# Two attentions with 16-wide heads: the weighting of the values two steps behind the scores instead of one, at another place of the step

## The chip, the core and the metric

The kernel runs as one program on one core of a Trainium2 chip. The metric is the device time of one execution in microseconds (us). Before the change three timed executions took 5182.06, 5189.7 and 5198.95 us; their median is 5189.7 us. One further execution was profiled, and all rows below come from it.

## What is computed

The program is a two-layer decoder on x of shape (8, 512, 256) with a context of (8, 1024, 256): a state-space block, a cross attention, a low-rank feed-forward, a self attention, a latent cross attention and a ternary feed-forward. The change touches the two attentions with 16 heads of width 16. Cut to what matters, each computes

```python
# cross attention: q from x (512 rows), k and v from the context (1024 rows)
logits  = einsum('bhqd,bhkd->bhqk', qh, kh) * (1 / sqrt(16))
weights = softmax(logits, axis=-1)
out     = einsum('bhqk,bhkd->bhqd', weights, vh)
x       = x + (out.reshape(b, 512, 256) @ wo.T + bo)
# self attention: the same with q, k, v from x, here 512 keys, and fc_w, fc_b
```

## The kernel before

One function, `attention`, does both; its tiles are called ca_... (with cl_... for the loaded operands) for the cross attention with 1024 keys and aa_... (al_...) for the self attention with 512 keys. The work is cut into 32 **units**: a batch and a group of four heads (`GH = 4`). A unit has `KT` **steps**, one for each 128 keys: eight in the first attention, four in the second. Every engine runs its own loop over units and steps in the written order, and semaphores hold an engine until its operands are there. No scheduler reorders anything.

In a step TensorE issues four **scores** (128 keys by 512 queries each, L1776). Heads 0 and 2 use the lower half of the array's rows, heads 1 and 3 the upper half, so two of them can run side by side. ScalarE takes the exponential of each score tile (L1871) and writes it to `pr`. The **weighting** (L1785) multiplies the four exponentials of a step with the values and adds them up in `o_ps`; it is four matmuls side by side in column groups, in float32 and so in two passes (x8 in the trace).

The softmax needs the maximum of each row before. TensorE computes the logits once more, the other way round, as **max pairs** (L1769, two matmuls side by side for two heads) into `m_ps`, and VectorE reduces each pair to maxima (L1909). This runs some pairs ahead of the scores, in the unit after the present one. The negated maxima go by DMA into a row of `qs`, so that the scores come out shifted.

Behind a unit's last step its output is normalised: ScalarE copies `o_ps` to `ot` (L1860, `keep_output`), TensorE **turns** it with four transposes (L1794), VectorE divides by the sums (L1926, L1930), after every second unit TensorE **turns back** (L1801), and TensorE **projects** (L1809); VectorE adds the projection to x (L1937). These stand in fixed steps: the projection in step 0 (`OUT`), the turn in step 2 (`TURN`), the turn back in step 3 (`BACK`) of even units.

What sets the order around the change:

- Scores share three banks, `S_BANKS = 3`, taken in turn. A score waits until the exponential of the score three before it is done (`score_bank`). A turn back takes one of these turns too.
- Max pairs, turns and projections share two tiles of `m_ps` in turn (`max_banks`). Each waits for the reader of the one two before it.
- `pr` holds the exponentials of two steps. ScalarE waits with a step until the weighting of two steps before is done (`pv_done`).
- `pairs_of` says where the max pairs of a step stand: `early` behind the second score, `late` ahead of the fourth, `behind` behind the weighting. In steps 0 and 2 with two pairs the second one is `behind`.

In step kt TensorE's order is: scores 0 and 1, early pair, turn or projection, score 2, late pair, score 3, weighting of the step before, trailing pairs.

SyncE loads the operands of later units; before it loads those for three units on it waits until the last weighting of the unit before is done (`pv_done`, KT times the unit).

Of the kernel before, what the change touches and what calls it, by code (L numbers as in the profile page):

```python
# [10 lines left out]
ACT = mybir.ActivationFunctionType  # L11
AX = mybir.AxisListType

P = 128
B, T, D = 8, 512, 256
# [15 lines left out]
GROUPS = 4  # L31
GH = HEADS // GROUPS
# [4 lines left out]
SLOTS = len(QPART)  # L37
# [1578 lines left out]
def attention(nc, io, g, semctx, tag, keys, loads, bo, bv, beside=None):  # L1616
# [6 lines left out]
    KT = keys // P  # L1623
# [3 lines left out]
    UNITS = B * GROUPS  # L1627
    S_BANKS = 3


    AHEAD, FIRST = 6, 3
    OUT, TURN, BACK = 0, 2, 3
    PAIRS = {8: (2, 2, 2, 2, 2, 2, 2, 2), 4: (1, 3, 1, 3)}[KT]
    CATCH_UP = {8: (1, 1, 1, 0, 0, 0, 0, 0), 4: (1, 0, 2, 0)}[KT]
# [4 lines left out]
    def after(unit, kt):  # L1639

        if kt == TURN and unit > 0:
            yield "turn", unit - 1
        if kt == BACK and unit > 0 and unit % 2 == 0:
            yield "back", unit // 2 - 1
        if kt == OUT and unit > GROUPS:
            yield "project", unit - GROUPS - 1

    def pairs_of(unit, kt):

        if unit == 0:  # L1650
            first = MP + FIRST + sum(PAIRS[:kt]) + sum(CATCH_UP[:kt])
            pairs = list(range(first, first + PAIRS[kt] + CATCH_UP[kt]))
            return pairs[0:1], pairs[1:2], pairs[2:]
        first = MP * (unit + 1) + AHEAD + sum(PAIRS[:kt])
        pairs = [j for j in range(first, first + PAIRS[kt]) if j < MP * UNITS]
        if PAIRS[kt] == 1:
            return [], pairs, []
        if PAIRS[kt] == 2 and kt in (OUT, TURN):
            return pairs[0:1], [], pairs[1:2]
        return pairs[0:1], pairs[1:2], pairs[2:]  # L1660

    s_turns, m_turns = Turns(S_BANKS), Turns(2)
# [20 lines left out]
    with ExitStack() as ctx:  # L1683
        pool_ = Pools(nc, ctx, tag)
        w_o, qs, ks, vs = loads.w_o, loads.qs, loads.ks, loads.vs
        pr = pool_.sb("pr", [P, 4, 2, T])
        mx = pool_.sb("mx", [P, 2, NT, GH, HALVES])
        neg = pool_.sb("neg", [P, NT, 32])
        turned_neg = pool_.sb("turned_neg", [P, 32, NT])
# [7 lines left out]
        s_ps = pool_.ps("s_ps", [P, S_BANKS, T])  # L1697
        o_ps = pool_.ps("o_ps", [P, T])
# [16 lines left out]
        with nc.Block() as block:  # L1715
# [21 lines left out]
            def _(pe):  # L1737
                def score_bank(kind, n):

                    before, i = s_turns.before(kind, n)  # L1740
                    if before == "tile":
                        pe.wait_ge(p_done, i + 1)
                    elif before == "back":
                        pe.wait_ge(on_t_done, i + 1)
                    return s_ps[:, s_turns.bank(kind, n), :]
# [14 lines left out]
                def max_pair(j):  # L1760

                    unit, y = j // MP, j % MP
                    u, r, qt, half = unit % GROUPS, y // (NT * HALVES), y // HALVES % NT, y % HALVES
                    if y == 0:
                        pe.wait_ge(keys_loaded[u], KEY_LOADS * (unit // GROUPS + 1))
                    out = max_banks("max", j)
                    for i in range(2):
                        rows = slice(64 * i, 64 * i + STACK)
                        last = pe.matmul(out[:, i, :], qs[rows, u, r, qt:T:NT], ks[rows, u, r, half * T:(half + 1) * T],  # L1769
                                         start=True, stop=True)  # L1770
                    last.then_inc(m_ready, 1)

                def scores(unit, u, kt, h):
                    rows, r = slice(64 * (h % 2), 64 * (h % 2) + STACK + 1), h // 2
                    out = score_bank("tile", GH * (unit * KT + kt) + h)
                    pe.matmul(out, ks[rows, u, r, kt * P:(kt + 1) * P], qs[rows, u, r, :], start=True, stop=True).then_inc(s_ready, 1)  # L1776

                def weigh(unit, u, kt):

                    if kt == 0:  # L1780
                        pe.wait_ge(ot_done, unit)
                        pe.wait_ge(values_loaded[u], VALUE_LOADS * (unit // GROUPS + 1))
                    pe.wait_ge(p_done, GH * (unit * KT + kt + 1))
                    for h in range(GH):
                        last = pe.matmul(o_ps[32 * h:32 * h + 32, :], vs[:, u, kt, h, :], pr[:, 2 * (kt % 2) + h // 2, h % 2, :],  # L1785
                                         start=(kt == 0), stop=(kt == KT - 1))
                    last.then_inc(pv_done, 1)

                def turn(unit):

                    pe.wait_ge(ot_done, unit + 1)
                    out = max_banks("turn", unit)
                    for qt in range(NT):
                        last = pe.transpose(out[:, 0, qt * P:(qt + 1) * P], ot[:, qt * P:(qt + 1) * P], g.ident[:, :])  # L1794
                    last.then_inc(turned, 1)
# [22 lines left out]
                for k in range(KD):  # L1818
                    last = pe.matmul(out[:, 0, 0:D], bv_wide[:, k, :], w_o[:, k, :], start=(k == 0), stop=(k == KD - 1))
                last.then_inc(bias_step, 1)  # L1820
                pe.wait_ge(ones_loaded, 32)
                for unit in range(UNITS):
                    u = unit % GROUPS
                    pe.wait_ge(shift_done, 64 * (unit + 1))
                    for kt in range(KT):
                        early, late, behind = pairs_of(unit, kt)
                        scores(unit, u, kt, 0)
                        scores(unit, u, kt, 1)
                        for j in early:
                            max_pair(j)  # L1830
                        for kind, n in after(unit, kt):
                            if kind == "turn":
                                turn(n)
                            elif kind == "back":
                                turn_back(n)
                            else:
                                project(n)
                        scores(unit, u, kt, 2)
                        for j in late:
                            max_pair(j)  # L1840
                        scores(unit, u, kt, 3)
                        if kt > 0:
                            weigh(unit, u, kt - 1)
                        elif unit > 0:
                            weigh(unit - 1, (u - 1) % GROUPS, KT - 1)
                        for j in behind:
                            max_pair(j)
                weigh(UNITS - 1, GROUPS - 1, KT - 1)
                turn(UNITS - 1)
                turn_back(UNITS // 2 - 1)  # L1850
                for n in range(UNITS - GROUPS - 1, UNITS):
# [2 lines left out]
            @block.scalar  # L1854
            def _(act):
                def keep_output(unit):

                    act.wait_ge(pv_done, KT * (unit + 1))
                    act.wait_ge(turned, unit)
                    act.activation(ot[:, :], o_ps[:, :], ACT.Copy).then_inc(ot_done, 1)  # L1860

                def keep_back(pair):
                    act.wait_ge(back, pair + 1)
                    if pair >= 2 * KD:
                        act.wait_ge(proj_ready, NT * (pair // KD - 1))
                    act.activation(on_t[:, pair // KD % 2, pair % KD, :], s_ps[:, s_turns.bank("back", pair), :], ACT.Copy).then_inc(on_t_done, 1)

                def weight(unit, kt, h):
                    n = GH * (unit * KT + kt) + h
                    act.wait_ge(s_ready, n + 1)  # L1870
                    act.activation(pr[:, 2 * (kt % 2) + h // 2, h % 2, :], s_ps[:, s_turns.bank("tile", n), :], ACT.Exp,  # L1871
                                   scale=scale).then_inc(p_done, 1)

                act.wait_ge(neg_turned, 1)
                shift_row(act, 0, 1)
                for unit in range(UNITS):
                    for kt in range(KT):
                        if kt == 1 and unit > 0:
                            keep_output(unit - 1)
                        if unit * KT + kt > 1:  # L1880

                            act.wait_ge(pv_done, unit * KT + kt - 1)
                        weight(unit, kt, 0)
                        weight(unit, kt, 1)
                        for kind, n in after(unit, kt):
                            if kind == "back":
                                keep_back(n)
                        weight(unit, kt, 2)
                        weight(unit, kt, 3)
                keep_output(UNITS - 1)  # L1890
                keep_back(UNITS // 2 - 1)
# [1624 lines left out]
```

## Time and profile before

| | |
|---|---|
| median of three timed executions | 5189.7 us |
| lowest, highest | 5182.06, 5198.95 us |
| span of the profiled execution | 5187.8 us |
| TensorE busy over the span | 4826.5 us, 93% |
| VectorE busy | 3645.6 us, 70% |
| ScalarE busy | 2944.7 us, 57% |
| first attention, first to last score | 987.5 to 1755.4 us |
| second attention, first to last score | 2104.4 to 2531.0 us |

The page gives the profiled execution's time as its span, from the first to the last instruction; no other time of it is on record. In a row of a timeline the first number is the start, the second the duration, both in us, then engine, line, operation, what it writes and reads, and how many instructions were merged into the row. An idle time in brackets names what ended it. TensorE's weight loads are an engine of their own there (PEld). The ends of matmuls are modelled, so distances are best taken from start to start.

### The profile page before, as it was taken

How to read it: one execution, taken by the hardware profiler on the slowest of the kernel's cores; microseconds unless marked ns; L12 is line 12 of the kernel's file. 1: busy time of each engine (PE TensorE's matmuls, PEld its weight loads, DVE VectorE, ACT ScalarE, POOL GpSimd, SP SyncE). 2: the span in 40 equal slices, each digit the busy share in tenths (PEclk: the TensorE clock that was granted, in tenths of full speed). 3: DMA queues.
4: the chain of work that ended last, by engine and by line, in shares of the span. 5: the costliest groups of instructions: out<-in, count | busy, mean ns of one | idle time of the engine just before them, and what ended most of it. 6: DMA issues, size and time to landing. Idle time of an engine off the chain costs nothing. (4 is left out here: it accounts for less than half of the span.)

```text
span 5187.8 us, 71148 instructions
## 1 busy us (share of the span) xinstructions
PE 4826.5 (93%) x23995; PEld 2643.1 (51%) x24010; DVE 3645.6 (70%) x6559; ACT 2944.7 (57%) x6256; POOL 2639.4 (51%) x1567
## 2 busy tenths in 40 slices
PE   6899997899999898899879999999999999999976
PEld 5555555344444487344445555555555555555533
DVE  8666666788888587788656666666676666666658
ACT  5677773477777654567534444444544444454457
POOL 5555554200000251530147878777787878777740
PEclk9999998799999999799989999999999999999989
DMA  6566667432222005432454333333334333343300
GB/s 219 194 232 239 232 231 237 133 88 71 74 74 69 12 1 184 124 92 82 155 142 98 80 95 88 88 90 85 96 80 98 86 90 90 86 97 78 90 17 29
DMA packets 344186, 576.28 MB, mean 111 GB/s; under 512 B 49120, under 2 KB 142368, under 8 KB 342800
## 3 DMA queue, kind: packets, MB, share of 16 engines
q1 hardware_dynamic: 341616, 567.53, 38.1%
q8 instruction: 193, 3.16, 0.3%
q10 hardware_dynamic: 2208, 4.20, 0.2%
q14 instruction: 169, 1.38, 0.1%
HBM read 335.54 MB, written 201.85 MB: 104 GB/s over the span
## 5 line engine op out<-in xcount | busy, mean ns | idle before, releaser
L3005 POOL TENSOR_TENSOR la_acc<-la_acc,la_pr 128x1024 f32<-128x1024 f32 x704 | 1696.6, 2410 | 491.9 <-ACT la_pr L2964 456.5
L2964 ACT ACTIVATE la_pr<-la_s_ps 128x512 f32<-128x512 f32 x1536 | 794.1, 603 | 972.4 <-PE la_s_ps L2813 970.3
L2820 PE MATMUL la_o_ps<-la_pr,lw_vf 128*64 128x512 f32 x3072 | 743.9, 605 | 0.0
L2812 PE MATMUL la_s_ps<-la_q_hl,lw_k_hh 128*128 128x512 f32 x1536 | 691.8, 450 | 1.8 <-ACT la_q_hs L2940 1.4
L1909 DVE TENSOR_REDUCE ca_mx<-ca_m_ps 128x2 f32<-128x1024 f32 x512 | 600.7, 1217 | 118.5 <-PE ca_m_ps L1769 118.5
L1871 ACT ACTIVATE ca_pr<-ca_s_ps 128x512 f32<-128x512 f32 x1024 | 542.0, 600 | 205.4 <-PE ca_s_ps L1776 202.1
L3026 DVE TENSOR_REDUCE la_mx<-la_m_ps 128x2 f32<-128x1024 f32 x384 | 462.9, 1205 | 212.0 <-PE la_m_ps L2795 203.8
L2813 PE MATMUL la_s_ps<-la_q_hs,lw_k_l 65*128 65x512 f32 x1536 | 608.3, 396 | 0.0
L3026 DVE TENSOR_REDUCE la_mx<-la_misc 128x2 f32<-128x1024 f32 x384 | 465.8, 1213 | 1.3 <-PE la_misc L2795 1.3
L2812 PEld LDWEIGHTS la_s_ps<-la_q_hl,lw_k_hh 128*128 128x128 f32 x1536 | 290.0, 189 | 243.2 <-ACT la_pr L2964 103.8
L2820 PEld LDWEIGHTS la_o_ps<-la_pr,lw_vf 128*64 128x64 f32 x3072 | 186.3, 136 | 346.4 <-issue 227.8
L1909 DVE TENSOR_REDUCE aa_mx<-aa_m_ps 128x2 f32<-128x1024 f32 x256 | 306.2, 1215 | 70.5 <-PE aa_m_ps L1769 67.3
L1871 ACT ACTIVATE aa_pr<-aa_s_ps 128x512 f32<-128x512 f32 x512 | 275.3, 602 | 121.7 <-PE aa_s_ps L1776 121.7
L1776 PE MATMUL ca_s_ps<-cl_qs,cl_ks 49*128 49x512 f32 x1024 | 324.9, 465 | 9.5 <-ACT ca_pr L1871 6.3
L2813 PEld LDWEIGHTS la_s_ps<-la_q_hs,lw_k_l 65*128 65x128 f32 x1536 | 292.3, 190 | 36.6
L3038 DVE RECIPROCAL la_rden<-la_den 128x128 f32<-128x128 f32 x256 | 241.1, 944 | 88.7 <-ACT la_den L2950 88.7
L2363 POOL MEMSET ff_zeros<- 128x4 f32 x1 | 0.1, 102 | 595.8 <-POOLq L3402 595.8
L3050 DVE TENSOR_TENSOR g_x<-g_x,la_misc 128x512 f32<-128x512 f32 x128 | 88.1, 688 | 302.0 <-PE la_misc L2839 302.0
L1769 PE MATMUL ca_m_ps<-cl_ks,cl_qs 48*128 48x512 f32 x1024 | 253.9, 492 | 41.2 <-DVE ca_mx L1909 35.3
L1785 PE MATMUL ca_o_ps<-ca_pr,cl_vs 128*32 128x512 f32 x2048 | 276.2, 612 | 0.0
L3021 DVE TENSOR_TENSOR la_q_hl<-la_misc,la_q_hl 64x512 fp32r<-64x512 f32 x128 | 88.1, 689 | 242.5 <-ACT la_q_hl L2930 240.4
L1776 PEld LDWEIGHTS ca_s_ps<-cl_qs,cl_ks 49*128 49x128 f32 x1024 | 135.5, 190 | 233.5 <-ACT ca_pr L1871 190.1
(414 smaller groups left out, 8980.3 us busy)
## 6 DMA issues: line engine op xcount, KB each, us to landing
lw_k_hh<-scratch_k_high SPq DMA_DIRECT2D x128, 512.0 KB, 6.5
scratch_k_high<-sc_k_high SPq DMA_DIRECT2D x128, 256.0 KB, 2.6
scratch_k_low<-sc_k_low SPq DMA_DIRECT2D x128, 256.0 KB, 2.8
lw_w_parts<-scratch_w_parts SPq DMA_DIRECT2D x64, 512.0 KB, 6.1
lw_k_l<-scratch_k_low SPq DMA_DIRECT2D x64, 512.0 KB, 8.4
lw_vf<-scratch_xv SPq DMA_DIRECT2D x64, 512.0 KB, 4.1
cl_ks<-scratch_k_rows SPq DMA_DIRECT2D x384, 64.0 KB, 2.8
scratch_vaug<-sc_v SPq DMA_DIRECT2D x16, 1024.0 KB, 4.4
```

What stands on the lines that cost most here:

```text
L1769: last = pe.matmul(out[:, i, :], qs[rows, u, r, qt:T:NT], ks[rows, u, r, half * T:(half + 1) * T], start=True, stop=True)
L1776: pe.matmul(out, ks[rows, u, r, kt * P:(kt + 1) * P], qs[rows, u, r, :], start=True, stop=True).then_inc(s_ready, 1)
L1785: last = pe.matmul(o_ps[32 * h:32 * h + 32, :], vs[:, u, kt, h, :], pr[:, 2 * (kt % 2) + h // 2, h % 2, :], start=(kt == 0), stop=(kt == K ...
L1871: act.activation(pr[:, 2 * (kt % 2) + h // 2, h % 2, :], s_ps[:, s_turns.bank("tile", n), :], ACT.Exp, scale=scale).then_inc(p_done, 1)
L1909: dve.tensor_reduce(mx[:, unit % 2, qt, r:GH:2, half], m_ps[:, m_turns.bank("max", j), :, :], AX.X, ALU.max).then_inc(m_reduced, 1)
L2812: pe.matmul(s_ps[:, bank, :], k_hh[:, par, h, keys], q_hl[:, par, h, :], start=True, stop=False)
L2813: pe.matmul(s_ps[:, bank, :], k_l1[:, par, h, keys], q_hs[:, par, h, :], start=False, stop=True).then_inc(s_ready, 1)
L2820: last = pe.matmul(o_ps[XD * h:XD * h + XD, :], vf[:, par, st, XD * h:XD * h + XD], pr[:, st % LAG, h, :], start=(st == 0), stop=(st == XT ...
L2964: act.activation(pr[:, st % LAG, h, :], s_ps[:, (2 * st + h) % 3, :], ACT.Exp, scale=scale).then_inc(p_done, 1)
L3005: pool.tensor_tensor(total, total, exps, ALU.add).then_inc(acc_done, 1)
L3026: dve.tensor_reduce(mx[:, qt, :, c], pair_banks(i)[:, :, :], AX.X, ALU.max).then_inc(m_reduced, 1)
L3038: dve.reciprocal(rden[:, part], den[:, part]).then_inc(rden_done, 1)
```

## The change

The weighting runs `LAG = 2` steps behind the scores instead of one, and `pr` has `SLOTS = 3` slots instead of two. In a step with neither turn, turn back nor projection it stands ahead of the third score; in a step with one of them it stands behind the third score, ahead of the late pair. The rule of `pairs_of` that put the second pair of steps 0 and 2 behind the weighting is gone: it is now `late` in every step with two pairs. ScalarE waits for the weighting of three steps before, and copies the finished output behind the first two exponentials of step 1 instead of ahead of them.

```diff
+    LAG, SLOTS = 2, 3
...
-        if PAIRS[kt] == 2 and kt in (OUT, TURN):
-            return pairs[0:1], [], pairs[1:2]
...
-        pr = pool_.sb("pr", [P, 4, 2, T])
+        pr = pool_.sb("pr", [P, SLOTS, 2, 2, T])
...
+                        step = unit * KT + kt
+                        if others:
+                            scores(unit, u, kt, 2)
+                        if step >= LAG:
+                            weigh(step - LAG)
+                        if not others:
+                            scores(unit, u, kt, 2)
                         for j in late:
                             max_pair(j)
                         scores(unit, u, kt, 3)
-                        if kt > 0:
-                            weigh(unit, u, kt - 1)
-                        elif unit > 0:
-                            weigh(unit - 1, (u - 1) % GROUPS, KT - 1)
                         for j in behind:
                             max_pair(j)
...
-                        if kt == 1 and unit > 0:
-                            keep_output(unit - 1)
-                        if unit * KT + kt > 1:
+                        if unit * KT + kt >= SLOTS:
-                            act.wait_ge(pv_done, unit * KT + kt - 1)
+                            act.wait_ge(pv_done, unit * KT + kt - SLOTS + 1)
                         weight(unit, kt, 0)
                         weight(unit, kt, 1)
+                        if kt == LAG - 1 and unit > 0:
+                            keep_output(unit - 1)
```

On TensorE, in plain steps of the first attention (steps 4 to 7 of a unit), before: the row of L1776 x2 is scores 0 and 1, L1769 x2 a max pair, L1785 x4 the weighting.

```order
L1776 MATMUL ca_s_ps<-cl_qs,cl_ks 128x512 x2
L1769 MATMUL ca_m_ps<-cl_ks,cl_qs 128x512 x2
L1776 MATMUL ca_s_ps<-cl_qs,cl_ks 128x512
L1769 MATMUL ca_m_ps<-cl_ks,cl_qs 128x512 x2
L1776 MATMUL ca_s_ps<-cl_qs,cl_ks 128x512
L1785 MATMUL ca_o_ps<-ca_pr,cl_vs 32x512 x4
```

The same steps with the change, where the scores are L1775, the max pairs L1768 and the weighting L1786; a row of x3 is the fourth score of one step and scores 0 and 1 of the next:

```order
L1775 MATMUL ca_s_ps<-cl_qs,cl_ks 128x512 x3
L1768 MATMUL ca_m_ps<-cl_ks,cl_qs 128x512 x2
L1786 MATMUL ca_o_ps<-ca_pr,cl_vs 32x512 x4
L1775 MATMUL ca_s_ps<-cl_qs,cl_ks 128x512
L1768 MATMUL ca_m_ps<-cl_ks,cl_qs 128x512 x2
```

The weighting has moved from behind the fourth score to between the first max pair and the third score, and the second pair and the fourth score now run into the next step's scores.

On TensorE, in step 0 of a unit with its projection (L1809) and in step 1 behind it, before:

```order
L1776 MATMUL ca_s_ps<-cl_qs,cl_ks 128x512 x2
L1769 MATMUL ca_m_ps<-cl_ks,cl_qs 128x512 x2
L1809 MATMUL ca_m_ps<-cl_w_o,ca_on_t 128x256 x2
L1776 MATMUL ca_s_ps<-cl_qs,cl_ks 128x512 x2
L1785 MATMUL ca_o_ps<-ca_pr,cl_vs 32x512 x4
L1769 MATMUL ca_m_ps<-cl_ks,cl_qs 128x512 x2
L1776 MATMUL ca_s_ps<-cl_qs,cl_ks 128x512 x2
L1769 MATMUL ca_m_ps<-cl_ks,cl_qs 128x512 x2
```

The same two steps with the change, the projection at L1810:

```order
L1775 MATMUL ca_s_ps<-cl_qs,cl_ks 128x512 x3
L1768 MATMUL ca_m_ps<-cl_ks,cl_qs 128x512 x2
L1810 MATMUL ca_m_ps<-cl_w_o,ca_on_t 128x256 x2
L1775 MATMUL ca_s_ps<-cl_qs,cl_ks 128x512
L1786 MATMUL ca_o_ps<-ca_pr,cl_vs 32x512 x4
L1768 MATMUL ca_m_ps<-cl_ks,cl_qs 128x512 x2
L1775 MATMUL ca_s_ps<-cl_qs,cl_ks 128x512 x3
L1768 MATMUL ca_m_ps<-cl_ks,cl_qs 128x512 x2
L1786 MATMUL ca_o_ps<-ca_pr,cl_vs 32x512 x4
```

The fourth score has moved from ahead of the weighting to behind it and behind the second max pair, and step 1 reaches its own weighting one max pair and one score earlier than it did.

## Rows read from the trace of the kernel before

**Rows 1.** Head of the page.

```profile
span 5187.8 us, 71148 instructions
```

**Rows 2.** Busy time by stretch: window, length, each engine's busy time, PEclk, DMA.

```profile
1300.00:1400.00 100.00, 95.86 (x581) 44.10 (x580) 84.41 (x88) 73.82 (x141) 0.00 (x0) 1.00 0.28 75
...
2300.00:2400.00 100.00, 97.30 (x561) 44.95 (x556) 83.25 (x100) 70.43 (x133) 30.76 (x13) 1.00 0.32 93
```

**Rows 3.** Waits, first attention: who waited for whom, total, times, longest.

```profile
ACT ca_pr L1871 <- PE ca_s_ps L1776: 202.1, 329, 2.5
PEld ca_s_ps L1776 <- ACT ca_pr L1871: 190.1, 350, 1.0
```

**Rows 4.** Timeline of TensorE, one plain step, first attention.

```profile
1319.68 0.50 PE L1776 MATMUL ca_s_ps<-cl_qs,cl_ks 49*128 49x512 f32 x2
...
1320.92 0.50 PE L1776 MATMUL ca_s_ps<-cl_qs,cl_ks 49*128 49x512 f32 x1
1321.35 1.07 PE L1785 MATMUL ca_o_ps<-ca_pr,cl_vs 128*32 128x512 f32 x8
1322.35 0.50 PE L1776 MATMUL ca_s_ps<-cl_qs,cl_ks 49*128 49x512 f32 x2
```

**Rows 5.** Timeline of ScalarE, the same step.

```profile
1320.27 2.07 ACT L1871 ACTIVATE ca_pr<-ca_s_ps 128x512 f32<-128x512 f32 x4 [0.61 <-PE ca_s_ps L1776]
```

**Rows 6.** Timeline of TensorE, steps 0 to 2, and the next unit's first.

```profile
1303.70 0.50 PE L1776 MATMUL ca_s_ps<-cl_qs,cl_ks 49*128 49x512 f32 x2
1304.04 0.40 PE L1769 MATMUL ca_m_ps<-cl_ks,cl_qs 48*128 48x512 f32 x2
1304.37 1.13 PE L1809 MATMUL ca_m_ps<-cl_w_o,ca_on_t 128*128 128x256 f32 x4
1305.43 0.51 PE L1776 MATMUL ca_s_ps<-cl_qs,cl_ks 49*128 49x512 f32 x2
...
1306.86 0.62 PE L1769 MATMUL ca_m_ps<-cl_ks,cl_qs 48*128 48x512 f32 x2
1307.32 0.40 PE L1776 MATMUL ca_s_ps<-cl_qs,cl_ks 49*128 49x512 f32 x2
1307.56 0.40 PE L1769 MATMUL ca_m_ps<-cl_ks,cl_qs 48*128 48x512 f32 x2
...
1308.81 0.63 PE L1769 MATMUL ca_m_ps<-cl_ks,cl_qs 48*128 48x512 f32 x2 [0.61 <-DVE ca_mx L1909]
1309.28 0.40 PE L1776 MATMUL ca_s_ps<-cl_qs,cl_ks 49*128 49x512 f32 x1
...
1311.27 0.66 PE L1794 MATMUL ca_m_ps<-g_ident,ca_ot 128*128 128x128 f32 x4
1311.85 0.50 PE L1776 MATMUL ca_s_ps<-cl_qs,cl_ks 49*128 49x512 f32 x2
...
1327.68 0.51 PE L1776 MATMUL ca_s_ps<-cl_qs,cl_ks 49*128 49x512 f32 x2
```

**Rows 7.** Timeline of VectorE, steps 0 and 1 of the same unit.

```profile
1304.48 1.23 DVE L1909 TENSOR_REDUCE ca_mx<-ca_m_ps 128x2 f32<-128x1024 f32 x1 [0.30 <-PE ca_m_ps L1769]
...
1307.53 3.49 DVE L1909 TENSOR_REDUCE ca_mx<-ca_m_ps 128x2 f32<-128x1024 f32 x3 [1.50 <-PE ca_m_ps L1769]
```

**Rows 8.** Timeline of TensorE, second attention, turns and projections of two units.

```profile
2304.20 0.63 PE L1794 MATMUL aa_m_ps<-g_ident,aa_ot 128*128 128x128 f32 x4 [0.28 <-DVE aa_mx L1909]
...
2310.97 1.13 PE L1809 MATMUL aa_m_ps<-al_w_o,aa_on_t 128*128 128x256 f32 x4
...
2317.75 0.63 PE L1794 MATMUL aa_m_ps<-g_ident,aa_ot 128*128 128x128 f32 x4 [0.27 <-DVE aa_mx L1909]
...
2324.01 1.13 PE L1809 MATMUL aa_m_ps<-al_w_o,aa_on_t 128*128 128x256 f32 x4
```

**Rows 9.** Timeline of VectorE, second attention, step 1.

```profile
2301.15 1.23 DVE L1909 TENSOR_REDUCE aa_mx<-aa_m_ps 128x2 f32<-128x1024 f32 x1 [0.64 <-PE aa_m_ps L1769]
```

**Rows 10.** Timeline of SyncE's queue, loads of later queries.

```profile
1323.04 2.77 SPq L1304 DMA_DIRECT2D cl_qs<-scratch_q_rows  x6
```

More of the change, by code:

```diff
@@ L1776, in scores, with weigh @@
                     pe.matmul(out, ks[rows, u, r, kt * P:(kt + 1) * P], qs[rows, u, r, :], start=True, stop=True).then_inc(s_ready, 1)
-                def weigh(unit, u, kt):
+                def weigh(step):
+                    unit, kt = step // KT, step % KT
+                    u = unit % GROUPS
                     if kt == 0:
@@ L1782, in weigh @@
                         pe.wait_ge(values_loaded[u], VALUE_LOADS * (unit // GROUPS + 1))
-                    pe.wait_ge(p_done, GH * (unit * KT + kt + 1))
+                    pe.wait_ge(p_done, GH * (step + 1))
                     for h in range(GH):
-                        last = pe.matmul(o_ps[32 * h:32 * h + 32, :], vs[:, u, kt, h, :], pr[:, 2 * (kt % 2) + h // 2, h % 2, :],
+                        last = pe.matmul(o_ps[32 * h:32 * h + 32, :], vs[:, u, kt, h, :], pr[:, step % SLOTS, h // 2, h % 2, :],
                                          start=(kt == 0), stop=(kt == KT - 1))
@@ L1830, in _ @@
                             max_pair(j)
-                        for kind, n in after(unit, kt):
+                        others = list(after(unit, kt))
+                        for kind, n in others:
                             if kind == "turn":
@@ L1837, in _ @@
                                 project(n)
-                        scores(unit, u, kt, 2)
+                        step = unit * KT + kt
[5 more added lines that the diff above has]
+                            scores(unit, u, kt, 2)
                         for j in late:
@@ L1841, in _ @@
                         scores(unit, u, kt, 3)
-                        if kt > 0:
-                            weigh(unit, u, kt - 1)
-                        elif unit > 0:
-                            weigh(unit - 1, (u - 1) % GROUPS, KT - 1)
                         for j in behind:
                             max_pair(j)
-                weigh(UNITS - 1, GROUPS - 1, KT - 1)
+                for step in range(UNITS * KT - LAG, UNITS * KT):
+                    weigh(step)
                 turn(UNITS - 1)
@@ L1870, in weight @@
                     act.wait_ge(s_ready, n + 1)
-                    act.activation(pr[:, 2 * (kt % 2) + h // 2, h % 2, :], s_ps[:, s_turns.bank("tile", n), :], ACT.Exp,
+                    act.activation(pr[:, (unit * KT + kt) % SLOTS, h // 2, h % 2, :], s_ps[:, s_turns.bank("tile", n), :], ACT.Exp,
                                    scale=scale).then_inc(p_done, 1)
```

## The prediction

> **What bounds the kernel now.** I read the head of the page first (the span), then busy time and clock by stretch, then the waits of the two attention stretches, then the timelines of TensorE, ScalarE and VectorE in a few steps. The profiled execution has a span of 5187.8 us [rows 1]; the median of the timed runs is 5189.7, 1.9 above it, and I add that at the end. The change touches two stretches only, the 1024-key attention (ca, eight steps a unit) and the 512-key one (al/aa, four steps). In both TensorE is busy 96 to 97% at a granted clock of 1.00, which is its 2.4 GHz level [rows 2]. That busy share is not a bound by itself, because the waits name a loop: ScalarE waits 202.1 us in 329 waits for a score tile, and the weight load of a score waits 190.1 us for an exponential [rows 3]. Each waits for the other, every step.
>
> The loop of a plain step of before stands in rows 4 and 5. First score at 1319.68; its exponential starts 0.59 later (1320.27); the fourth score takes the bank which that exponential frees and starts 0.65 later (1320.92); the weighting follows the lone score by 0.43 (1321.35); the next step's first score follows the weighting by 1.00 (1322.35). 0.59 + 0.65 + 0.43 + 1.00 = 2.67, the whole step. The max pairs and the third score lie beside the exponential and cost nothing.
>
> More constants from rows 6: from a pair of scores to the max pair behind it 0.34 (1303.70 to 1304.04), from a max pair to work of another kind 0.33 (to 1304.37), projection to next score 1.06, turn to next score 0.58 (1311.27 to 1311.85; a turn back is also four 128x128 transposes, I take the same), a max pair straight behind a weighting holds the next score up by 0.46 (1306.86 to 1307.32), and each further matmul in the same half of the rows costs 0.24 (1307.32 to 1307.56). The 0.10 between 0.34 and 0.24 is the weight load that is not hidden behind another matmul, so a score with a hidden load reaches its exponential after 0.59 - 0.10 = 0.49. A max pair reaches VectorE after 0.44 (1304.04 to 1304.48), its reduction releases TensorE after 1.28 (1307.53 to 1308.81), and reductions in a row follow at (3.49 - 1.23) / 2 = 1.13 [rows 6, 7].
>
> **The change, part by part.** *Plain steps.* The weighting now stands between the first max pair and the third score and takes weights two steps old, so it no longer waits for anything. What is late next is a score bank: there are still three, and four scores a step, so the second score of a step takes the bank of the third score of the step before. That third score is now issued behind the weighting. The new loop is: third score, 0.59 to its exponential, 0.65 to the next step's second score, 0.34 to the max pair behind it, 0.33 to the weighting, 1.00 to the third score: 2.91. It is longer than 2.67 by 0.24, because a max pair (0.34 + 0.33) has taken the place of the 0.43 behind a lone score. Could TensorE reach that second score so late that the bank is free? It reaches it 0.34 + 0.24 + 0.24 = 0.82 after the third score, and the bank is free after 0.59 + 0.65 = 1.24, so it waits 0.42. What is queued behind the waiting score is everything: the max pair, the weighting and the third score.
>
> No row of before has a max pair directly ahead of a weighting. The nearest are the max pair ahead of the projection (0.33) and the lone score ahead of the weighting (0.43); I take 0.33 and keep 0.43 for the upper end. Below, a loop without the pair at all would be 2.67 (second rival).
>
> *Steps with a projection P, turn T or turn back B.* There the third score stays ahead, and the weighting stands alone on the path: second score waiting on the plain step before (0.59 + 0.65 + 0.34 + 0.33 = 1.91), the extra work, 0.43, weighting 1.00, then max pair, fourth score, next step's second score and max pair (0.46 + 0.24 + 0.24 + 0.33 = 1.27), the next weighting 1.00. From third score to third score over two steps: 5.61 + extra, so 6.67 with P and 6.19 with T.
>
> A new wait at P and T: its bank of m_ps must first be reduced, and the pair behind the third score is issued 0.34 after it, so 0.34 + 0.44 + 1.28 = 2.06 against 1.91: 0.15 each. B takes a score bank and waits for the exponential of the fourth score of the step before: 0.46 + 0.49 + 0.65 = 1.60 after the weighting, against 1.27: 0.33.
>
> *First attention, per unit of eight steps.* An odd unit (no B): 6.67 + 6.19 + 4 x 2.91 + 0.30 = 24.80. An even one: 6.67, then T and B in a row 1.91 + 0.58 + 0.43 + 1.00 + 1.27 + 0.58 + 0.43 + 1.00 + 1.27 + 1.00 = 9.47, then 3 x 2.91, and waits 0.30 + 0.33: 25.50. Before, a unit is 23.98 (1303.70 to 1327.68 [rows 6]). This counts all the gains too: the two steps in which before waits for VectorE (1308.81, [rows 6]) lose that wait, since the second max pair no longer trails the weighting. So +0.82 and +1.52. With 13 units of each kind that have a projection (5 to 30): 13 x 2.34 = +30 us. Units 0 to 4 and the last, where some of this work is missing, I count at nothing.
>
> *Second attention, four steps.* Here VectorE times P and T as well, so I go from one to the other. From P: third score 1.06, weighting 1.49, max pair 2.49 (its matmul 2.71, reduction 3.15), next first score 2.95, second 3.19, max pair 3.43, whose reduction comes after the one before, 3.15 + 1.13 = 4.28. From that reduction to T before takes 2301.15 to 2304.20 = 3.05 (it holds the negation, its transpose and one more reduction), so T is at 7.33. Before it is 2310.97 to 2317.75 = 6.78 [rows 8, 9]: +0.55. From T without B: 0.58 + 0.43 + 1.00 = 2.01, scores 2.47 and 2.71, max pair 2.95, weighting 3.28, third score 4.28, its pair 4.62, reduction 5.06, P at 6.34, against 6.26 (2317.75 to 2324.01): +0.08. With B: B at 2.47 + 0.49 + 0.65 = 3.61, score 4.19, weighting 4.62, pair 5.84, reduction 6.28, P at 7.56, against 6.77 (2304.20 to 2310.97): +0.79. Two units: 0.55 x 2 + 0.08 + 0.79 = 1.97, times 13 is +26 us.
>
> *Edits at nothing.* The third slot only costs space. ScalarE's copy of the finished output moves behind two exponentials of step 1 and now waits for the weighting of that same step; the third exponential behind it could start 1.00 + 0.59 = 1.59 after the weighting starts. The weighting ends after 1.07, ScalarE sees an end some 0.09 later (0.59 less the 0.50 that a score lasts), and one tile follows another there by about 0.5, since four take 2.07: 1.66, so it costs under 0.1 in a unit [rows 4, 5]. The loads of later keys wait for the last weighting of a unit, now a step later (some 3 us); they are issued at 1323.04, while the weighting they wait for lies ahead of the max pair of 1306.86 [rows 6, 10], so 16 us cover it; without that cover it would cost those 3 us a unit.
>
> *A rule weighed.* The timelines show what a change of tiling costs here: 0.43 and 0.33 in front, 1.00 with the weighting itself [rows 4, 6]. The Trainium skill (TensorEngine Tiling (Array Packing), Key Properties) says that changing the tiling mode, not just the tile, drains TensorE. Both orders change it twice in a plain step and four times in a step with T, so by the rule alone the change moves nothing and the time stays 5190; by the rows what counts is what stands ahead of the drain on the loop.
>
> Sum: 5187.8 + 30 + 26 = 5244; with the 1.9 to the median, **5246 us**.
>
> **Rivals.** *One, faster: TensorE's own work becomes the bound.* Place: the second score of each plain step. If its bank were free in time, plain steps would run at 1.00 + 0.34 + 3 x 0.24 + 0.33 = 2.39, the pair with P 6.15 and with T 5.67; a unit is 21.4 against 24.0, 26 units give -68: 5122, with the second attention, timed by VectorE, unchanged. It decides as soon as exponential and release take under 0.82 instead of 1.24. For it: the weighting needs nothing fresh any more. Against: 0.59 and 0.65 stand in every plain step, and no edit shortens them.
>
> *Two, milder: the max pair gets past the waiting second score.* Then the weighting follows a lone score again and the loop is back at 2.67. An odd unit loses 6 x 0.24 and ends at 23.4, an even one 5 x 0.24, at 24.3; 13 x (-0.6 + 0.3) = -4, and with the +26 of the second attention 5212. Against: at 1308.81 a max pair waits for VectorE, and the fourth score behind it only starts at 1309.28, though its bank was free by 1307.32 + 0.49 + 0.65 = 1308.46 [rows 6]. The Trainium skill (TensorE: Matmul & The Clock Gate, Part 3) has matmuls in strict order and lets only weight loads go ahead; no more than that is needed for the forecast, and this row agrees.
>
> *Three, no change:* the drains and waits trade places and the sum stays within noise, 5190. For it: the same instructions, and as many changes of tiling. Against: the loop above, which is longer by its own constants.
>
> **How the numbers follow.** Forecast 0.80, one 0.06, two 0.08, three 0.06. The forecast's own range is 5220 to 5262: 0.10 more at the max pair ahead of the weighting, in some 6 legs of 26 units and in fewer of the second attention, gives +18; a third of the expected loss not arriving, since small leads add up over steps, gives -20 or so. To hold 8 in 10 with the rivals I go down to 5208 and up to 5266. No change means within 0.3%, 5174 to 5205, about what a measurement of this kernel tells apart. Faster is rival one, 0.06; same is rival three and part of two, 0.09; slower 0.85.
>
> **What would show it.** In the profile after: plain steps of the first attention 2.9 apart instead of 2.67, with the weight load of the second score alone waiting 0.4 for an exponential; the weighting straight behind a max pair by 0.33; no step with 1 us of waiting for VectorE between its max pairs; turn backs waiting 0.3 for an exponential; turns and projections of the second attention 0.1 to 0.8 later. I am wrong if plain steps are 2.4 (rival one) or 2.67 (two), or if the granted clock in these stretches leaves 1.00.

## The result, and the profile after

Four executions of the changed kernel took 5250.04, 5254.49, 5270.02 and 5271.38 us, median 5262.3; the kernel before took 5182.06 to 5198.95, median 5189.7. The ratio is 1.013, with a 95% interval of 1.011 to 1.0151: slower. A second set, beside its own executions of the kernel before (median 5187.6), gave 1.0156 [1.0137, 1.0176]. The times follow the mean granted clock of their execution: 0.968 in the two short ones, 0.964 in the two long ones. The profiled execution is the shortest (5250.04), so the rows below show 60 us of loss, and 12 us more to the median are not in them.

The head of the page after, for [rows 1]:

```profile
span 5248.2 us, 71146 instructions
```

From the first to the last step's exponentials the first attention grew from 766.4 to 789.9 us (+23.5), the second from 425.0 to 461.2 (+36.1). The two make 59.6 of the span's 60.4.

Timeline of TensorE after, one plain step of the first attention, for [rows 4]; the x2 row of L1775 is the fourth score and the next step's first, run together:

```profile
1327.43 0.50 PE L1775 MATMUL ca_s_ps<-cl_qs,cl_ks 49*128 49x512 f32 x1
1327.43 0.73 PE L1768 MATMUL ca_m_ps<-cl_ks,cl_qs 48*128 48x512 f32 x2
1327.89 0.51 PE L1775 MATMUL ca_s_ps<-cl_qs,cl_ks 49*128 49x512 f32 x2
1328.61 0.50 PE L1775 MATMUL ca_s_ps<-cl_qs,cl_ks 49*128 49x512 f32 x1 [0.21 <-ACT ca_pr L1876]
1328.62 0.73 PE L1768 MATMUL ca_m_ps<-cl_ks,cl_qs 48*128 48x512 f32 x2
1329.28 1.06 PE L1786 MATMUL ca_o_ps<-ca_pr,cl_vs 128*32 128x512 f32 x8
1330.27 0.50 PE L1775 MATMUL ca_s_ps<-cl_qs,cl_ks 49*128 49x512 f32 x1
```

and ScalarE in the same step, for [rows 5]:

```profile
1327.96 2.07 ACT L1876 ACTIVATE ca_pr<-ca_s_ps 128x512 f32<-128x512 f32 x4 [0.78 <-PE ca_s_ps L1775]
```

The forecast loop is there link by link: third score 1327.43, its exponential 1327.96 (0.53), the next step's second score 1328.61 (0.65), the weighting 1329.28 (0.67, with the max pair between), the next third score 1330.27 (0.99). That is 2.84, and the steps of a unit come out at 2.85 against 2.67. The wait stands where it was expected, at the second score (0.21 of it before the matmul; its weight load waits 0.65), and in the views of waits (for [rows 3]) the first attention now has

```profile
PEld ca_s_ps L1775 <- ACT ca_pr L1876: 281.6, 409, 0.9
ACT ca_pr L1876 <- PE ca_s_ps L1775: 236.8, 284, 2.2
...
PEld ca_m_ps L1768 <- DVE ca_mx L1914: 41.7, 51, 0.8
```

The score's weight load waits 281.6 us for an exponential instead of 190.1. The last row was, before,

```profile
PEld ca_m_ps L1769 <- DVE ca_mx L1909: 84.8, 97, 1.7
```

so the pair that no longer trails the weighting did give something back, and the new loop took more.

At the projection and at the turn back of the first attention (for [rows 6]) stand the two small waits that were forecast, here 0.23 and 0.31:

```profile
1335.27 1.10 PE L1810 MATMUL ca_m_ps<-cl_w_o,ca_on_t 128*128 128x256 f32 x4 [0.23 <-DVE ca_mx L1914]
...
1345.75 0.63 PE L1802 MATMUL ca_s_ps<-g_ident,ca_on 128*128 128x128 f32 x4 [0.31 <-ACT ca_pr L1876]
```

Busy time by stretch, for [rows 2]: window, length, TensorE, its weight loads, VectorE, ScalarE, GpSimd, then PEclk and DMA. The first row is the first attention, the rest the second:

```profile
1300.00:1400.00 100.00, 92.82 (x556) 42.59 (x553) 82.15 (x85) 69.53 (x135) 0.00 (x0) 1.00 0.26 70
...
2150.00:2300.00 150.00, 134.72 (x765) 64.19 (x764) 112.79 (x135) 96.84 (x183) 54.79 (x53) 0.97 0.34 92
2300.00:2400.00 100.00, 89.48 (x500) 43.21 (x500) 72.52 (x90) 62.18 (x118) 44.90 (x18) 0.95 0.29 86
2400.00:2500.00 100.00, 89.18 (x515) 43.38 (x515) 74.19 (x90) 64.15 (x121) 0.00 (x0) 0.99 0.27 74
2500.00:2595.00 95.00, 85.71 (x457) 37.62 (x453) 53.48 (x67) 58.67 (x111) 0.00 (x0) 0.90 0.15 44
```

In the second attention the granted clock leaves 1.00, where before it held 1.00 from 2150 us to the last score:

```profile
2150.00:2300.00 150.00, 144.72 (x834) 66.74 (x832) 124.29 (x147) 105.34 (x199) 46.88 (x43) 1.00 0.32 88
...
2500.00:2532.00 32.00, 30.11 (x174) 12.51 (x174) 14.65 (x22) 24.68 (x48) 0.00 (x0) 1.00 0.01 2
```

This was not in the forecast's sum. Its place, in TensorE's timeline of a unit of the second attention (for [rows 8]):

```profile
2254.77 1.10 PE L1810 MATMUL aa_m_ps<-al_w_o,aa_on_t 128*128 128x256 f32 x4 [0.71 <-DVE aa_mx L1914]
...
2258.48 1.06 PE L1786 MATMUL aa_o_ps<-aa_pr,al_vs 128*32 128x512 f32 x8
...
2262.29 1.09 PE L1795 MATMUL aa_m_ps<-g_ident,aa_ot 128*128 128x128 f32 x4 [1.04 <-DVE aa_mx L1914]
2263.30 0.79 PE L1775 MATMUL aa_s_ps<-al_qs,al_ks 49*128 49x512 f32 x1
2264.03 1.86 PE L1786 MATMUL aa_o_ps<-aa_pr,al_vs 128*32 128x512 f32 x8
2265.82 0.62 PE L1768 MATMUL aa_m_ps<-al_ks,al_qs 48*128 48x512 f32 x2
```

TensorE waits 0.71 at the projection and 1.04 at the turn for VectorE. Behind the second wait the turn takes 1.09 instead of 0.63 and the weighting 1.86 instead of 1.06: the trace gives the granted clock as 0.50, its 1.2 GHz level, from 2262.3 to 2265.7. Then the max pair is back at 0.62. The turn step of this unit takes 5.97 us from exponential to exponential, where undisturbed units have 4.17. Eight of the units 2 to 30 have such a stretch in this execution; one of them (unit 2) also waits 1.33 us for a DMA of its keys.

### The profile page after: what moved, and what is told of

Read it like the earlier page. It is cut to its first block and busy times, and to the rows that moved or that the text cites. A ratio compares the mean times of both kernels' runs of the same rounds, so it can differ in the third digit from the quotient of the medians.

```text
span 5248.2 us, 71146 instructions
## 1 busy us (share of the span) xinstructions
PE 4832.7 (92%) x23995; PEld 2654.1 (51%) x24010; DVE 3651.9 (70%) x6559; ACT 2935.0 (56%) x6256; POOL 2638.5 (50%) x1567
## 5 line engine op out<-in xcount | busy, mean ns | idle before, releaser
L1775 PE MATMUL ca_s_ps<-cl_qs,cl_ks 49*128 49x512 f32 x1024 | 351.3, 443 | 42.4 <-ACT ca_pr L1876 42.4
L1768 PE MATMUL ca_m_ps<-cl_ks,cl_qs 48*128 48x512 f32 x1024 | 357.9, 521 | 13.2 <-DVE ca_mx L1914 7.3
L1775 PEld LDWEIGHTS ca_s_ps<-cl_qs,cl_ks 49*128 49x128 f32 x1024 | 165.4, 192 | 294.1 <-ACT ca_pr L1876 281.6
L1786 PE MATMUL ca_o_ps<-ca_pr,cl_vs 128*32 128x512 f32 x2048 | 273.6, 606 | 0.2 <-ACT ca_pr L1876 0.2
```

## The experiments

These are the theories that the expectations weigh, by their letters. **A:** everything comes from the order in TensorE's queue: in plain steps the max pair ahead of the weighting stands on the loop of the three score banks, and around turns and projections the weighting stands on VectorE's path. **B:** the second attention's drops of the clock come from something earlier, such as the first attention's change; then an order changed in one attention alone would show it. **C:** TensorE's own sequence, with its changes of tiling, sets the step. **D:** the longer lag and the third slot cost by themselves. **E:** VectorE's reductions already set the first attention. **F** came from the rows above: part of the second attention's loss is TensorE's clock behind waits for VectorE. Its rival is **G:** the drops come by chance, or from something else than these waits.

**The order changed in the first attention only.** The second keeps lag, slots and place of before.

```diff
-    LAG, SLOTS = 2, 3
+    LAG, SLOTS = (2, 3) if KT == 8 else (1, 2)
-                        if step >= LAG:
+                        if step >= LAG and LAG == 2:
...
+                        if step >= LAG and LAG == 1:
+                            weigh(step - LAG)
```

> The changed order in the first attention alone; the second keeps the order, lag and slots of before. Theory A (the loop third score, exponential, bank, second score, max pair, weighting): the first attention loses what it lost with the whole change, last step 23 us later, plain steps 2.85, and nothing else moves: 5190 + 23 = 5213, range 5207 to 5222. Units of the second attention are back at 13.0 and 13.5 us with a granted clock of 1.00. Rival B (the drops of the granted clock in the second attention come from something that happens earlier, not from its own waits): drops there remain with its order unchanged, and the time is 5220 to 5235.

Measured: 5217.3 us against 5195.0 for the kernel before, ratio 1.0047 [1.003, 1.0064]. The first attention takes 789.7 as in the changed kernel, the second 423.1 as before, at a clock of 1.00:

```profile
2150.00:2300.00 150.00, 142.72 (x822) 65.67 (x820) 123.93 (x145) 104.14 (x196) 52.74 (x52) 1.00 0.34 95
2300.00:2400.00 100.00, 97.47 (x562) 45.52 (x561) 82.71 (x97) 70.25 (x133) 44.85 (x18) 1.00 0.34 100
```

The two losses are separate, and with its own order of before the second attention keeps its clock: B is out.

**Half of each exponential, changed kernel and kernel before.** The same edit in both, to see whether ScalarE's duration is on the loop.

```diff
-  act.activation(pr[..., :], s_ps[..., :], ACT.Exp,
+  act.activation(pr[..., 0:T // 2], s_ps[..., 0:T // 2], ACT.Exp,
```

> The changed kernel, but ScalarE takes the exponential of only the first 256 of 512 queries of each score tile (the other weights stay at one, so this part of the output is left out); an exponential then takes about 0.37 instead of 0.60 us. Theory A: the exponential of the third score is in the loop once, so a plain step falls by 0.23, from 2.85 to 2.62, and the second score still waits; steps with extra work do not change much; about 5250 - 30 = 5220. Rival C (TensorE's own sequence, its changes of tiling and drains, sets the step): plain steps stay at 2.85.

> The same halved exponentials in the kernel before (that part of the output is left out). Theory A: there the exponential of the first score is in the loop once, so plain steps fall from 2.67 to about 2.4 to 2.6 (VectorE's two reductions, 2.28, come near); about 5190 - 20 = 5170. Rival C: plain steps stay at 2.67.

Measured, one execution each: 5224.7 and 5176.8. Plain steps of the changed kernel fell from 2.85 to 2.62 to 2.67, those of before from 2.67 to between 2.45 and 2.52 in three of the four; step 6 took 2.80, longer than before, and why was not tried. The exponential of the changed kernel (1.36 us for four instead of 2.07) gives back what its release takes less, 0.65 - 0.43 = 0.22 a step. In both kernels the exponential is on the loop, and C, by which the steps would have stayed, is out.

**The lag alone.** Before with lag 2 and three slots, the weighting left behind the fourth score.

```diff
-                        if kt > 0:
-                            weigh(unit, u, kt - 1)
-                        elif unit > 0:
-                            weigh(unit - 1, (u - 1) % GROUPS, KT - 1)
+                        if unit * KT + kt >= LAG:
+                            weigh(unit * KT + kt - LAG)
```

> The kernel before with the lag of two steps and the three slots alone: the weighting stays behind the fourth score, the max pairs stay where they were, the copy of the finished output moves to the start of step 2. Theory A: the loop is that of before (first score, exponential, fourth score, weighting, next first score), since the weighting's own operands never ended a wait: plain steps 2.67, 5190, range 5183 to 5200. Rival D (the lag and the later copy of the output cost by themselves): plain steps or steps 2 and 3 longer, 5210 or more.

Measured: 5201.0 against 5195.0, ratio 1.0006 [0.9991, 1.002]; plain steps 2.67. Lag and slot bring nothing, and cost little: step 2 takes 3.13 instead of 3.04, and units 5 to 29 of the first attention 602.8 instead of 599.6. D is out as the cause of a loss of 23.5 us there.

**The weighting behind the lone third score.** Two orders with lag 1 and two slots of before, and with the changed kernel's `pairs_of`. In the string E is the early pair, L the late one, X the trailing ones, W the weighting, O the turn or projection.

```diff
+   for piece in "01EO23LXW" if others else "01EL2W3X":
...
+   for piece in "0E1O23LXW" if others else "E01L2W3X":
```

> Lag of one step and two slots as before. Plain steps: scores 0 and 1, both max pairs, score 2, weighting, score 3; steps with extra work: scores 0 and 1, first pair, extra work, scores 2 and 3, second pair, weighting. Theory A: the weighting now runs while the first score's exponential does, so the fourth score finds its bank free, and what follows the third score no longer holds a max pair and a weighting; the remaining loop is third score, weighting (0.43), fourth score (1.00), its exponential, the bank of the next step's third score (0.53 + 0.65): 2.61. Plain steps 2.6, steps of the first attention that follow extra work about 2.2, two units 46.3 instead of 47.9; second attention two units 25.6 instead of 26.6: 5190 - 24 - 16 = 5150, range 5140 to 5165, granted clock 1.00 in both. Rival C (the weighting in the middle of a step costs by its changes of tiling): plain steps 2.8 or more, 5210 or more.

> As the run with the weighting behind the third score, but the first max pair stands ahead of score 0 in plain steps and between scores 0 and 1 in steps with extra work. Theory A: the pair fills the time in which score 0 or 1 waits for its bank, and VectorE gets it sooner: two units 45.3 in the first attention (before 47.9) and 25.3 in the second (before 26.6): 5190 - 40 - 20 = 5130, range 5118 to 5148. Rival E (VectorE's reductions, 18 to 20 us a unit, already set the first attention): no more than with the weighting behind the third score, 5150.

Measured: 5149.4, ratio 0.9915 [0.9899, 0.9931]; and 5127.1, ratio 0.987 [0.9855, 0.9884]. Two units of the first and the second attention take 46.3 and 25.6 us in the first order and 45.3 and 25.2 in the second, as forecast, so E is out too. The second order is 70 us below the kernel before beside it (5196.9), and 135 below the changed kernel. TensorE in its plain step:

```profile
1327.46 1.07 PE L1783 MATMUL ca_o_ps<-ca_pr,cl_vs 128*32 128x512 f32 x8
1328.45 0.50 PE L1774 MATMUL ca_s_ps<-cl_qs,cl_ks 49*128 49x512 f32 x1
...
1329.64 0.49 PE L1774 MATMUL ca_s_ps<-cl_qs,cl_ks 49*128 49x512 f32 x1
1330.06 1.07 PE L1783 MATMUL ca_o_ps<-ca_pr,cl_vs 128*32 128x512 f32 x8
```

```profile
1328.99 2.06 ACT L1863 ACTIVATE ca_pr<-ca_s_ps 128x512 f32<-128x512 f32 x4 [0.76 <-PE ca_s_ps L1774]
```

Its loop is a lone score to its exponential 0.54 (1328.45 to 1328.99), the release 0.65 (1329.64), 0.42 to the weighting, 0.99 to the next lone score: 2.60. The same loop of banks, without the pair. That alone is worth only 0.06 a step against before. Most of the gain lies in steps 0 to 3 of a unit, 11.73 us instead of 13.31 in an odd unit. No pair trails the weighting there any more, and VectorE's waits for a max pair in the first attention fall, before and in this order:

```profile
DVE ca_mx L1909 <- PE ca_m_ps L1769: 117.9, 215, 2.1
...
DVE ca_mx L1901 <- PE ca_m_ps L1767: 61.1, 184, 2.1
```

In the changed kernel, which has no trailing pair either, they are 125.9. There steps 1 and 3 of an odd unit are 0.9 and 1.0 us shorter than before, and steps 0 and 2 longer by as much (4.48 and 3.94 instead of 3.52 and 3.03). So it fits that the dropped rule of `pairs_of` is a good part of the change, and that the place of the weighting hid it; no run has the rule alone, so this is not shown.

**The weighting ahead of the turn or projection.** The changed kernel, but the weighting stands ahead of the extra work too.

```diff
+                        if others and step >= LAG:
+                            weigh(step - LAG)
                         for kind, n in others:
...
-                        if others:
-                            scores(unit, u, kt, 2)
```

> The changed kernel with one thing moved: in steps with a turn, a turn back or a projection the weighting stands ahead of that work instead of behind the third score. Theory A: in the first attention what the weighting leaves behind the third score it adds ahead of the extra work, two units stay at 49.6 to 50.0; in the second the weighting (1.00) fills the wait for VectorE ahead of the turn and the projection, two units fall from 28.6 to about 25.9 (before 26.6), and with the idle time the drops of the clock go: 5190 + 23 - 10 = 5203, range 5195 to 5215. Rival G (the drops of the clock do not depend on this wait): 5215 to 5230 with drops in the second attention.

Measured: 5202.2 against 5196.9, ratio 1.0024 [1.0004, 1.0044]. Plain steps stay at 2.85. The second attention's units take 12.66 and 13.28, less than before (13.03 and 13.53). Their turns and projections wait for nothing, and from unit 1 to unit 30 the clock does not fall: the second attention's whole loss came from the weighting behind turn and projection. The times scatter from 5192 to 5231 with mean clocks of 0.972 to 0.962. The profiled execution was a long one, and it shows the clock low at the start of the first attention:

```profile
1000.00:1060.00 60.00, 59.85 (x214) 21.20 (x214) 34.24 (x34) 27.92 (x54) 7.11 (x4) 0.50 0.22 64
```

Its first five units took 147.2 us against 121.2 in the changed kernel, so here the start at the lower clock cost some 26 us. The profiled execution of the kernel before also had the clock at 0.50 in its first unit, from 992.7 to 1009.8 us.

**Work in the waits.** The changed kernel, with the second score computed several times over in turn and projection steps of the second attention (for theory F), run twice, the second time beside the changed kernel.

```diff
+                    for _ in range(again):
+                        pe.matmul(out, ks[...], qs[...], start=True, stop=True)
...
-  scores(unit, u, kt, 1)
+  scores(unit, u, kt, 1, {TURN: 4, OUT: 2}.get(kt, 0) if KT == 4 and unit > GROUPS else 0)
```

> The changed kernel with more work: in the second attention score 1 is computed five times over in turn steps and three times over in projection steps (same operands, same bank, only the last one signals), which fills the wait for VectorE ahead of the turn and the projection. Theory F (the drops of the granted clock in the second attention follow from TensorE standing idle 0.7 to 1.3 us ahead of turns and projections): the clock stays at 1.00 there, no step is 1 to 2 us longer than its like, and the second attention from its first to its last step takes about 450 us instead of 461: 5245 to 5250, with a narrower scatter. Rival G (the drops come by chance, or from the waits elsewhere in the step): drops remain, 5255 to 5275.

> The changed kernel once more, so that the next two stand beside it on one chip. 5250 to 5271 us as before, the scatter going with the mean granted clock.

> The changed kernel with some 160 more score matmuls in the turn and projection steps of the second attention, beside the changed kernel. Theory F (part of the second attention's loss is TensorE dropping to its lower clock behind waits for VectorE; work in the waits keeps it up): 8 to 18 us faster than the changed kernel, in spite of some 40 us more TensorE work, and no stretch from the sixth unit on under a clock of 1.00. Rival (the drops of the changed kernel are scatter of the chip that hits any kernel): same or slower than the changed kernel.

Measured: 5246.3, ratio 1.0105 [1.0079, 1.0131]; then 5243.5, 1.011 [1.0086, 1.0135], against 5265.6, 1.0156 [1.0137, 1.0176], for the changed kernel beside it. With more work the median is 22 us lower, the intervals just apart; single executions overlap (5234.1 to 5263.5 with the filler, 5243.2 to 5279.0 without). The clock in the second run's second attention:

```profile
2300.00:2400.00 100.00, 97.79 (x558) 50.87 (x562) 75.73 (x92) 65.38 (x123) 44.86 (x18) 1.00 0.31 91
2400.00:2500.00 100.00, 98.33 (x562) 50.62 (x565) 75.58 (x91) 65.83 (x123) 0.00 (x0) 1.00 0.26 73
2500.00:2570.00 70.00, 67.85 (x387) 34.33 (x380) 46.80 (x58) 46.44 (x88) 0.00 (x0) 1.00 0.17 50
```

and in the changed kernel beside it:

```profile
2300.00:2400.00 100.00, 88.79 (x510) 43.49 (x507) 75.33 (x91) 64.52 (x122) 44.86 (x18) 0.98 0.31 90
2400.00:2500.00 100.00, 89.90 (x512) 43.44 (x511) 73.63 (x91) 63.43 (x120) 0.00 (x0) 0.97 0.26 73
```

Units 5 to 29 take 359.1 and 358.9 us with the filler, 368.9 and 364.2 without. With it the clock does not fall in these units, so F holds for them, at 5 to 10 us. The whole second attention gains less: 457.1 and 452.0 us with the filler, where about 450 was forecast, 461.2 and 453.1 without. In the first of the two, units 2 and 3, which have no filler, ran at a fallen clock. The rest of the 22 us lies in executions without a profile; where their clock fell can't be read, and that it is the filler's is not shown.

The length of a wait alone does not decide. In the changed kernel all 25 turns of units 5 to 29 wait 0.80 to 1.04, and the clock fell at six of them in one profile and at four in the other, each time in an odd unit, where the projection ahead of the turn waits 0.71 instead of 0.47. In the kernel before with halved exponentials most turns wait 0.46, and the clock fell at two; in the order with the pair first most wait 0.48, and it fell at none.

**The early pair off the loop.** The changed kernel, but in plain steps the early pair stands behind the third score.

```diff
-                        for j in early:
-                            max_pair(j)
...
                         if not others:
                             scores(unit, u, kt, 2)
+                            for j in early:
+                                max_pair(j)
```

> The changed kernel with the early max pair of plain steps behind the third score instead of ahead of the weighting, all else as changed. Theory A (the max pair ahead of the weighting stands on the loop of score banks; 0.34 + 0.33 of the 2.85): with it gone the bank is free 0.53 + 0.65 = 1.18 after the third score, but TensorE then reaches the second score only 0.34 + 4 x 0.24 = 1.30 after it, so the plain step is 1.30 + 0.42 + 1.00 = 2.72, some 5 of them a unit, 30 units, and about 5243 us. Rival (what matters is the change of tiling, two of them in either order): 2.85 stays, 5262.

Measured: 5581.3, ratio 1.0756 [1.0727, 1.0784], a miss of 340 us. The plain steps did what A says: undisturbed ones, in units 1 and 3, are 2.96, 2.61, 2.81 and 2.41, mean 2.70, against 2.72 forecast and 2.85. What was forgotten is what stands behind the two pairs in a row. TensorE, at a projection of the first attention:

```profile
1322.75 1.05 PE L1768 MATMUL ca_m_ps<-cl_ks,cl_qs 48*128 48x512 f32 x4
1323.64 0.80 PE L1775 MATMUL ca_s_ps<-cl_qs,cl_ks 49*128 49x512 f32 x3
1324.81 0.62 PE L1768 MATMUL ca_m_ps<-cl_ks,cl_qs 48*128 48x512 f32 x2 [0.38 <-DVE ca_mx L1917]
1326.04 1.10 PE L1810 MATMUL ca_m_ps<-cl_w_o,ca_on_t 128*128 128x256 f32 x4 [0.60 <-DVE ca_mx L1917]
1327.07 0.76 PE L1775 MATMUL ca_s_ps<-cl_qs,cl_ks 49*128 49x512 f32 x1
1327.76 1.93 PE L1786 MATMUL ca_o_ps<-ca_pr,cl_vs 128*32 128x512 f32 x8
```

and VectorE:

```profile
1323.53 3.49 DVE L1917 TENSOR_REDUCE ca_mx<-ca_m_ps 128x2 f32<-128x1024 f32 x3 [0.41 <-PE ca_m_ps L1768]
```

Three reductions come in a row. The third pair waits 0.38 for the first of them and the projection 0.60 for the second, and behind these waits the weighting takes 1.93 at the lower clock:

```profile
1300.00:1400.00 100.00, 94.39 (x427) 39.77 (x423) 61.66 (x65) 56.33 (x105) 0.00 (x0) 0.73 0.19 53
```

In units 1 to 4, which have no projection, the turn waits the same 0.60 and the clock holds, and a unit is at most as long as in the changed kernel (23.12 against 23.46, 24.14 against 24.22). From unit 5 on units take 27 to 35 us. This fits F; no run filled these waits, so how much of the loss is the clock's and how much the waits' own is not shown.

## Why the prediction was right, point by point

- *The bound.* Right: banks and exponentials bind plain steps, TensorE's busy share does not. Halving the exponential moves the step, the lag alone does not.
- *Plain steps, 2.91.* They are 2.85. The term that is off is the 0.59 from third score to exponential: it was taken from a pair of scores, and the third score now stands alone and takes 0.53. The 0.33 from max pair to weighting, which no row of before had, is right: the pair's first matmul starts beside the second score, its second 0.34 later (1328.95), and the weighting 0.33 behind that.
- *P, T, B.* 0.15 forecast for P and T, 0.23 and 0.15 measured; 0.33 for B, 0.31 measured.
- *First attention, +30.* Odd units 24.80 forecast, 24.63 measured; even ones 25.50, and 25.39. Twenty-five units (5 to 29) grew by 25.3 us, where 13 x 0.82 + 12 x 1.52 = 28.9 was forecast; 0.06 in each of their 88 plain steps is 5.3, more than the 3.6 missing, and the other steps came out a little longer. Units 0 to 4, counted at nothing, became 2.8 shorter. That is hardly the order's doing: units 1 to 4 grew by 1.4, and the first unit fell from 30.00 to 25.83, of which the kernel before ran 18 us at the fallen clock and the changed one 11. With equal clocks the 23.5 would be some 4 us more, an estimate from these units.
- *Second attention, +26.* Two undisturbed units grew by 2.0 to 2.3, from 26.55 to 28.6 to 28.8 (1.97 forecast), and link by link: from P to T 7.29 (7.33 forecast), from T to P 6.38 (6.34), with B 7.63 (7.56). But units 5 to 29 grew by 36.9 us, and some 10 of that is the clock, as the filler shows. The first five units became 5.6 shorter and the last two 4.9 longer.
- *The step that failed* is the condition named last, that the granted clock stays at 1.00. It holds in the first attention and fails in the second. The forecast took the lengthened waits for VectorE at their own length only. In the profiled execution, 10 us too little in the second and 6.5 too much in the first attention nearly cancel (60 measured, 56 forecast), which is luck. At the median, 16 us too little remain: 4 in the profiled execution and 12 between it and the median, of which only the mean granted clock is on record.
- *Rivals.* One is out: in a plain step the second score's weight load waits 0.65 for the exponential (0.4 forecast). Two is out: the max pair starts behind the second score (1328.61 and 1328.62), and the step is not 2.67. Three is out by the interval. The number of changes of tiling, by which alone the time would have stayed at 5190, did not decide: the orders of 2.60, 2.67 and 2.85 a step change it equally often.

## What to carry to other kernels

Where a ring of buffers binds, write the loop from buffer to buffer, and keep off it what needs nothing from it: what stands between the instruction that waits for a bank and the one that fills the bank needed next is paid in every turn. An operand that is ready earlier gains nothing then. And when an order makes TensorE wait longer for another engine, look at the granted clock behind the wait before you price it by its own length.

## What was not expected of the hardware

Filling waits of TensorE with 162 matmuls whose results nobody reads made 25 units of the second attention 5 to 10 us shorter, and the median was 22 us lower. And a rearrangement that added waits of 0.7 to 1 us in two steps of eight put the granted clock of a 100 us stretch at 0.73, and the kernel ended 7.6% above the one before. The same 0.60 wait at a turn, with no projection's waits in the unit, left the clock at full speed. What exactly tips it was not tried.
